# Graph attention with layer norm: no dummy matmuls on TensorE, q's first chunk by halves of the tokens

### What does this kernel compute?

```python
q, k, v = (heads(x @ W + b) for W, b in ((Wq, bq), (Wk, bk), (Wv, bv)))
scores = jnp.einsum('bhqd,bhkd->bhqk', q, k) / math.sqrt(32)
scores = jnp.where(adj[:, None] == 0, -jnp.inf, scores)
attn = jax.nn.softmax(scores, axis=-1)
out = jnp.einsum('bhqk,bhkd->bhqd', attn, v)
y = x + (out.transpose(0, 2, 1, 3).reshape(b, s, 512) @ Wo + bo)
return (y - mean(y)) / sqrt(var(y) + 1e-5)        # over the last axis
```

### Which lines change?

The warm-up and the dummies in `project_first` go. q's chunk 0 has a function of its own, `first_q_chunk`, which goes by halves of the tokens and, within them, of the columns for the two products with the hi part of the weights; VectorE makes the pieces for it in `first_pieces`, with x's lo part by halves of the tokens. The number of `x_lo_ready` counts rises by one for it. The lists of VectorE, ScalarE and GpSimd are put in another order, and the store of pair 0 is issued behind the last transposing DMA.

```diff
-    WARM_UP = 14
-    WARM_UP_COLS = 104
-    RAMP_COLS = 160
+        def x_lo_count(g, c):
+            return g * CH + c + HG
...
             transpose_across(4)
-            store(0)
             transpose_across(5)
             transpose_across(6)
             transpose_across(7)
+            store(0)
...
 (ScalarE, the end of its list)
             copy_diagonal(7)
-            normalise(2)
             sum_squares(3)
             sum_squares(4)
             attention_hi(6)
-            normalise(3)
+            normalise(2)
             attention_hi(7)
             sum_squares(5)
+            normalise(3)
             normalise(4)
             bring_in_square_root()
...
+            def first_pieces():
+                for i, cols in enumerate(in_parts("q", 0)):
+                    ts = slice(i * HOST_GN, (i + 1) * HOST_GN)
+                    dve.wait_ge(w_part_in("q", 0, i), 16)
+                    nc.vector.tensor_copy(w_hi["q"][:, 0, cols], staged["q"][:, 0, cols]).then_inc(w_hi_ready["q"], 1)
+                    dve.wait_ge(x_hi_ready, i + 1)
+                    nc.vector.tensor_tensor(x_lo[:, 0, 0, ts], x_raw[:, 0, 0, ts], x_hi[:, 0, 0, ts].bitcast(F32),
+                                            ALU.subtract).then_inc(x_lo_ready, 1)
+                weight_lo("q", 0)
...
 (VectorE, the start of its list)
-            weight_hi("q", 0)
-            weight_lo("q", 0)
-            split_lo(0, 0)
+            first_pieces()
             weight_lo("k", 0)
+            weight_hi("q", 1)
             split_lo(0, 1)
-            weight_hi("q", 1)
             weight_lo("q", 1)
-            weight_hi("q", 2)
             weight_lo("k", 1)
-            weight_hi("q", 3)
-            weight_lo("q", 2)
             weight_lo("k", 2)
             split_lo(0, 2)
+            weight_hi("q", 2)
+            weight_lo("q", 2)
             split_lo(0, 3)
+            weight_hi("q", 3)
+            weight_lo("k", 3)
             weight_lo("q", 3)
...
+            def first_q_chunk():
+                for g in range(HG):
+                    ts = slice(g * HOST_GN, (g + 1) * HOST_GN)
+                    for part, cols in enumerate(in_parts("q", 0)):
+                        ms = range(cols.start // P, cols.stop // P)
+                        pe.wait_ge(x_hi_ready, g + 1)
+                        pe.wait_ge(w_hi_ready["q"], part + 1)
+                        for m in ms:
+                            nc.tensor.matmul(ps_r[:, m, ts], w_hi["q"][:, 0, m * P:(m + 1) * P], x_hi[:, 0, 0, ts],
+                                             start=g == 0, stop=False)
+                        pe.wait_ge(x_lo_ready, g + 1)
+                        for m in ms:
+                            nc.tensor.matmul(ps_r[:, m, ts], w_hi["q"][:, 0, m * P:(m + 1) * P], x_lo[:, 0, 0, ts],
+                                             start=False, stop=False)
+                pe.wait_ge(w_lo_ready["q"], 1)
+                for m in range(CH):
+                    nc.tensor.matmul(ps_r[:, m, :], w_lo["q"][:, 0, m * P:(m + 1) * P], x_hi[:, 0, 0, :],
+                                     start=False, stop=False)
...
-            for _ in range(WARM_UP):
-                nc.tensor.matmul(ps_r[:1, 0, :WARM_UP_COLS], nc.const_aps.tensor(0.0, [P, 1]),
-                                 nc.const_aps.tensor(0.0, [P, WARM_UP_COLS]), start=True, stop=True)
-            for c in range(CH - 1):
+            first_q_chunk()
+            project_first("k", ps_s, 0)
+            for c in range(1, CH - 1):
                 project_first("q", ps_r, c)
                 project_first("k", ps_s, c)
```

More of the change, by code:

```diff
@@ L302, in _ @@
                 load_weight("v", Wv, c)
-            sp.wait_ge(x_lo_ready, CH)
+            sp.wait_ge(x_lo_ready, x_lo_count(0, CH - 1))
             for c in range(CH):
@@ L381, in _ @@
             shift(0)
+            divide(0)
             shift(1)
-            divide(0)
-            divide(1)
             shift(2)
@@ L387, in _ @@
             shift(3)
+            divide(1)
+            divide(2)
             add_output_bias(1)
             add_output_bias(2)
-            divide(2)
             add_output_bias(3)
             add_output_bias(4)
+            divide(3)
             add_output_bias(5)
-            divide(3)
+            add_output_bias(6)
             shift(4)
             shift(5)
-            add_output_bias(6)
             add_output_bias(7)
+            negate_mean(0)
             divide(4)
-            negate_mean(0)
             negate_mean(1)
             inverse_deviation(0)
+            divide(5)
             shift(6)
-            divide(5)
             shift(7)
+            inverse_deviation(1)
+            negate_mean(2)
             divide(6)
-            negate_mean(2)
-            inverse_deviation(1)
             divide(7)
+            negate_mean(3)
             inverse_deviation(2)
-            negate_mean(3)
             negate_mean(4)
@@ L513, in _ @@
             split_hi(1, 0)
+            weight_hi("k", 3)
             split_hi(1, 1)
-            split_hi(1, 2)
             weight_hi("v", 0)
             weight_hi("v", 1)
+            split_hi(1, 2)
             split_hi(1, 3)
-            weight_hi("k", 3)
+            weight_hi("v", 2)
             q_to_sbuf(0)
+            weight_hi("o", 0)
+            weight_hi("o", 1)
             q_to_sbuf(1)
             q_to_sbuf(2)
[L523 to L526, removed]
             q_to_sbuf(3)
             k_to_sbuf(4)
+            weight_hi("v", 3)
             weight_hi("o", 2)
+            k_to_sbuf(5)
+            exponential(0)
             weight_hi("o", 3)
-            exponential(0)
-            k_to_sbuf(5)
             exponential(1)
@@ L535, in _ @@
             q_to_sbuf(5)
-            q_to_sbuf(6)
             k_to_sbuf(6)
             exponential(2)
+            q_to_sbuf(6)
+            exponential(3)
             copy_diagonal(0)
-            exponential(3)
-            copy_diagonal(1)
             q_to_sbuf(7)
             k_to_sbuf(7)
+            copy_diagonal(1)
+            copy_diagonal(2)
             attention_hi(0)
             attention_hi(1)
+            copy_diagonal(3)
             exponential(4)
-            copy_diagonal(2)
             exponential(5)
-            copy_diagonal(3)
             sum_squares(0)
+            sum_squares(1)
             attention_hi(2)
@@ L553, in _ @@
             normalise(0)
+            copy_diagonal(4)
             exponential(6)
-            sum_squares(1)
-            copy_diagonal(4)
             exponential(7)
+            sum_squares(2)
             copy_diagonal(5)
-            sum_squares(2)
             normalise(1)
@@ L626, in mask_scores @@
                     dve.wait_ge(no_edge_ready, 1)
-                    dve.wait_ge(x_lo_ready, GROUPS * CH)
+                    dve.wait_ge(x_lo_ready, x_lo_count(GROUPS - 1, CH - 1))
                 if p == 2:
@@ L696, in normalise_last_first_half @@
                                         rstd[:, LAST:], ALU.subtract, ALU.mult).then_inc(last_normed, 1)
-            weight_hi("q", 0)
-            weight_lo("q", 0)
-            split_lo(0, 0)
+            first_pieces()
             weight_lo("k", 0)
+            weight_hi("q", 1)
             split_lo(0, 1)
-            weight_hi("q", 1)
             weight_lo("q", 1)
-            weight_hi("q", 2)
             weight_lo("k", 1)
-            weight_hi("q", 3)
-            weight_lo("q", 2)
             weight_lo("k", 2)
             split_lo(0, 2)
+            weight_hi("q", 2)
+            weight_lo("q", 2)
             split_lo(0, 3)
+            weight_hi("q", 3)
+            weight_lo("k", 3)
             weight_lo("q", 3)
+            split_lo(1, 0)
             weight_lo("v", 0)
-            transpose_biases()
-            mark_missing_edges()
-            split_lo(1, 0)
             split_lo(1, 1)
-            weight_lo("k", 3)
             split_lo(1, 2)
@@ L723, in _ @@
             first_k_to_sbuf(1)
-            weight_lo("o", 0)
+            transpose_biases()
+            mark_missing_edges()
             first_k_to_sbuf(2)
             first_k_to_sbuf(3)
-            weight_lo("v", 2)
+            weight_lo("o", 0)
             weight_lo("o", 1)
@@ L731, in _ @@
             find_max(0)
+            weight_lo("v", 2)
             find_max(1)
+            sum_rows(0)
             weight_lo("o", 2)
             weight_lo("o", 3)
-            sum_rows(0)
             mask_scores(2)
-            sum_rows(1)
             weight_lo("v", 3)
             find_max(2)
+            transpose_blocks(0)
             mask_scores(3)
             find_max(3)
-            transpose_blocks(0)
-            v_to_sbuf(0)
+            sum_rows(1)
             sum_rows(2)
             transpose_blocks(1)
+            v_to_sbuf(0)
             sum_rows(3)
@@ L752, in _ @@
             v_to_sbuf(2)
+            transpose_blocks(3)
             find_max(5)
+            v_to_sbuf(3)
             attention_lo(0)
```

(26 more changed lines are left out.)

### What did one profiled run look like?

How to read it: one execution, slowest core, us unless ns; L and a number is a source line. 1 busy time by engine, 2 the same in 40 slices (tenths; PEclk the granted TensorE clock), 3 DMA queues, 4 the chain that set the end, 5 groups by cost and what they waited for, 6 DMA issues and landing times.

```text
span 114.9 us, 3402 instructions; the slowest of 8 cores (113.5 to 114.9 us)
## 1 busy us (share of the span) xinstructions
PE 107.4 (93%) x1454; PEld 86.5 (75%) x1454; DVE 78.6 (68%) x113; ACT 65.5 (57%) x107; POOL 50.0 (44%) x59
## 2 busy tenths in 40 slices
PE   7689999999999999999999999999999999899930
PEld 5445888888887888888888788878888887678920
DVE  0175338098939999997836988998997853505471
ACT  4141625369450075259880079936699559984961
POOL 1000000000000775779999699358987730061430
PEclk9999999999999999999999999999999999999996
DMA  2699899981000079898320022300026112442225
GB/s 88 177 234 249 294 305 261 362 251 70 0 6 0 6 86 66 126 371 300 86 69 6 0 56 68 72 0 6 6 69 181 27 27 70 110 173 91 91 91 183
DMA packets 9183, 13.60 MB, mean 118 GB/s; under 512 B 1360, under 2 KB 3920, under 8 KB 9168
## 3 DMA queue, kind: packets, MB, share of 16 engines
q1 hardware_dynamic: 8736, 12.99, 41.9%
q10 hardware_dynamic: 432, 0.39, 1.0%
HBM read 9.18 MB, written 2.10 MB: 98 GB/s over the span
## 4 chain that ended last, share of the span: by engine, by line
PE 84%; DMA 6%; SPq 5%; DVE 1%; issue 1%; ACT 1%; ACTq 0%
PE ps_r L798 14%; PE ps_r L799 13%; PE ps_r L800 13%; PE ps_r L914 6%; PE ps_r L918 6%; PE ps_r L915 6%; PE ps_s L878 5%; SPq L271 4%; DMA x_raw<-in_xT 4%; PE ps_r L897 4%; PE ps_r L813 3%; PE ps_r L818 3%; PE ps_r L823 3%; PE ps_s L813 3%; PE ps_s L818 2%; PE ps_s L823 2%
## 5 line engine op out<-in xcount | busy, mean ns | idle before, releaser
L342 POOL TENSOR_TENSOR x_raw<-x_raw,row_max 128x1024 f32<-128x1024 f32 x8 | 15.6, 1960 | 38.1 <-DVE row_max L639 38.1
L464 ACT COPY w_stage<-w_stage 32x512 f32<-32x512 f32 x32 | 19.7, 616 | 3.2 <-PE ps_r L897 2.3
L349 POOL TENSOR_TENSOR x_raw<-x_raw,row_inv 128x1024 f32<-128x1024 f32 x8 | 15.6, 1947 | 5.3 <-DVE row_inv L645 5.3
L914 PE MATMUL ps_r<-wo_hi,oT_hi 128*128 128x512 f32 (+1 forms) x36 | 13.2, 373 | 0.0
L454 ACT ACTIVATE x_raw<-x_raw 128x1024 f32<-128x1024 f32 x8 | 8.5, 1062 | 8.1 <-POOL x_raw L342 8.0
L915 PE MATMUL ps_r<-wo_lo,oT_hi 128*128 128x512 f32 (+1 forms) x36 | 12.9, 367 | 0.0
L798 PE MATMUL ps_r<-wv_hi,x_hi 128*128 128x512 f32 x32 | 12.9, 404 | 0.0
L799 PE MATMUL ps_r<-wv_lo,x_hi 128*128 128x512 f32 x32 | 12.5, 390 | 0.0
L800 PE MATMUL ps_r<-wv_hi,x_lo 128*128 128x512 f32 x32 | 12.5, 389 | 0.0
L633 DVE TENSOR_TENSOR x_raw<-ps_s,no_edge 128x1024 f32<-128x1024 f32 x8 | 9.5, 1204 | 3.3 <-PE ps_s L878 3.3
L655 DVE STREAM_TRANSPOSE w_stage<-x_raw 128x1024 f32<-128x1024 f32 x8 | 9.8, 1219 | 2.3 <-POOL x_raw L349 2.3
(11 more groups left out here) (84 smaller groups left out, 232.8 us busy)
## 6 DMA issues: line engine op xcount, KB each, us to landing
resid<-in_x SPq DMA_DIRECT2D x4, 512.0 KB, 12.0
w_stage<-w_stage SPq DMA_DIRECT2D x32, 64.0 KB, 2.0
x_raw<-in_xT SPq DMA_DIRECT2D x7, 256.0 KB, 8.2
out<-resid SPq DMA_DIRECT2D x7, 256.0 KB, 2.2
w_stage<-in_Wk SPq DMA_DIRECT2D x4, 256.0 KB, 8.1
w_stage<-in_Wv SPq DMA_DIRECT2D x4, 256.0 KB, 7.7
x_raw<-in_Wo SPq DMA_DIRECT2D x4, 256.0 KB, 5.5
w_stage<-in_Wq SPq DMA_DIRECT2D x3, 256.0 KB, 8.5
```

The lines of the kernel that those rows point to most:

```text
L342: nc.gpsimd.tensor_tensor(scores[p % SB], scores[p % SB], row_max[:, p % SB, :].unsqueeze(2).to_broadcast([P, HEADS, NODES]), ALU.subtract ...
L349: nc.gpsimd.tensor_tensor(scores[p % SB], scores[p % SB], row_inv[:, p % SB, :].unsqueeze(2).to_broadcast([P, HEADS, NODES]), ALU.mult).th ...
L464: nc.scalar.copy(probsT[p % 2][quadrant(b, h), h], blocksT[p % 2][quadrant(b, h), h]).then_inc(diag_copied, 1)
L914: nc.tensor.matmul(bank, hi[:, c], w_hi["o"][:, c, cols], start=c == 0, stop=False)
```

### What were the times without the change?

| | |
|---|---|
| time, median of 3 runs | 117.05 us (116.85 to 117.38) |
| the profiled execution | 116.69 us |
| its span, slowest core | 114.9 us (cores 113.5 to 114.9) |
| TensorE busy | 107.4 us, 93% |
| VectorE, ScalarE, GpSimd busy | 78.6, 65.5, 50.0 us |
| TensorE's share of the chain of waits | 84% |
| mean granted clock of TensorE, by core | 0.988 to 0.999 |

### Did it help?

New time over old: 1.0155, so slower.

| | before | after |
|---|---|---|
| median, both timed in turn | 117.19 us | 119.18 us |
| range of six runs | 116.85 to 117.87 | 118.75 to 121.29 |
| span of the profiled execution, slowest core | 114.9 us (core 6) | 117.3 us (core 3) |
| spans of the eight cores | 113.5 to 114.9 | 114.4 to 117.3 |
| TensorE busy, slowest core | 107.4 us | 105.0 us |

The ratio is 1.0155 with an interval of 1.0118 to 1.0192: the change costs about 1.8 us. The ratios leave out executions in which one die took longer at a lower clock, or which took over 1.5% more than the kernel's fastest; medians and ranges hold them.

What follows compares the result with a forecast made beforehand. TensorE was taken to bound the kernel, so head changes reach the end. Head -2.0 - 0.4 + 1.9 = -0.5 us, tail up to +0.2, middle neutral: about -0.4 us, giving 116.6 us, range 115.6 to 117.8.

Steps and rivals of the forecast that it cites:

- the 0.5 us that was forecast for it: Head, q's first chunk: -2.0 us for dummies, -0.4 for early products, +1.9 for the lower clock, together -0.5 us.
- The dummies and the slow products beside them cost 2.0 us, which go: First 24 products of q and k: three pairs of dummies (1.1 us) and the slower pace beside them go, -2.0 us.
- Four half-width products run early and save 0.4 us: Head: q's first half of the columns is ready at 3.85 us, four half-width products run before 6 us, -0.4 us.
- The lower clock level lasts until about 10 us and costs 1.9 us: Head without warm-up: real products run at half pace until about 10 us, 3.8 us of work lose 1.9 us.
- The late normalise costs up to 0.2 us: ScalarE's end: a normalise moved behind the last oT_hi adds 0.8 us where 0.64 us of waiting was left; up to +0.2 us.
- The reordered lists are neutral in the middle, as TensorE shows no wait there: Middle of the kernel: TensorE shows no wait, so the reordered splits were expected to change nothing.
- The way to the other side: the lower level lasts to 13 us, 118.0 us: Head: lower clock level until about 13 us loses 3.4 us instead of 1.9, time 118.0 us; slower overall had chance 0.23.

### Why was the prediction wrong?

The prediction was 116.6 us, a gain of 0.4 us; measured were 119.18 us and a loss of 1.55%. The largest cause that the runs show is not the missing dummies but the new order of the engines' lists that came with them: it cost 0.9 us on the mean core, 0.70 us of it by one late normalise at the end and about 0.2 us in the middle. With the changed lists and the old head (dummies, undivided first chunk and all) the kernel was still 0.77% slower than before (interval 0.46 to 1.09%). With the one normalise put back in the changed kernel the ratio to the kernel before was 0.9986 (0.9946 to 1.0026), from six of its ten runs; the median of all ten was 0.3% above. That 0.9 us is all of the loss when the changed kernel was timed again (0.61%, 0.8 us of span) and about half of it in the first comparison. The other part is the head, the work on q's first chunk: it did not give the 0.5 us that was forecast for it to the slowest core, whose time is the kernel's. In the first profile it cost that core 0.58 us.

- **The dummies and the slow products beside them cost 2.0 us, which go.** They did go. Net of the slower clock the mean core is the better for it: with the same lists, spans averaged 114.78 us with the new head and 115.37 us with the old one, a gain of 0.6 us where 0.5 us was forecast. In the first profile even the mean core gained nothing: it began chunk 1 at 13.0 us, and at 12.9 us before. The slowest core of each run, 116.01 against 116.07 us, had nothing of it: it lay 1.2 us behind the mean core with the new head and 0.7 us with the old one.
- **Four half-width products run early and save 0.4 us.** They ran, at 3.9 to 4.5 us, on every core. On the cores where Wq's second half landed late (a cast at 5.7 to 6.3 us) they were followed by a pause. The prediction's 5.76 us for both second halves was x's; on the same core VectorE could cast Wq's only at 5.95 us.
- **The lower clock level lasts until about 10 us and costs 1.9 us.** This step failed for the core that counts. 10 us is right as the mean of the eight cores (10.3 us in the first profile, by the spacing of the products), but it was a single number for all of them. Four products taking 1.71 us, instead of 0.91, show the lower level; it ended at 8.4 us on the fastest core and near 12 us on the two slowest. On the slowest core dense work began at 6.66 us, 0.4 us later than in the kernel before, and some 5 us of it ran at half pace: by these figures an estimated loss of about 2.5 us instead of the 1.9 us of the sum. Chunk 1 there started at 14.29 us instead of 13.71, where the sum had it 0.5 us earlier than before. A late landing costs a pause; whether it delays the clock's rise too is not settled. The level rose at 10.1 to 12.2 us on the four cores with a late second half of Wq and at 8.4 to 9.7 us on the four others, but when the kernel ran again it rose at 10.5 us on the one late core and at 10.3 and 10.7 us on two that were not late. With the 14 warm-up dummies alone put back, the six cores that kept their clock started chunk 1 at 11.5 us in the mean, against 13.0 us in the changed kernel and 12.9 us before. The Trainium skill, "TensorE: Matmul & The Clock Gate", Part 1, states that TensorE runs at 1.2 GHz until it has been busy for a while and that the point of the rise depends on when the work meets the activity monitor; the traces agree in so far as the rise came after several microseconds of products, at 8.4 to 12.2 us from core to core in the first profile.
- **The late normalise costs up to 0.2 us.** This step failed in its mechanism: the wait that was to absorb the added work absorbed none of it, and the normalise cost 0.70 us on every core. The 0.64 us of idle time before the last normalise was taken for room. But that wait is for GpSimd, which waits for the squares that ScalarE itself makes earlier in the same list, so it moves along with the list. The true room was the 1.6 us of idle time *ahead* of the last oT_hi (ScalarE's rounded copy of the last attention output), and the change took work out of exactly that place. With this normalise moved back alone, the time from the end of the last attend to the end of the span fell from 14.0 to 13.3 us.
- **The reordered lists are neutral in the middle, as TensorE shows no wait there.** They cost about 0.2 us: from chunk 1 to the last but one attend the eight cores took 86.2 us in the mean instead of 85.9. GpSimd's division ahead of pair 1's shift delayed an exponential on ScalarE, two copies of q stood behind it, and TensorE waited for the bank of one of them, at 50.4 us on the slowest core, and on all eight in the first profile. A busy TensorE before a change tells nothing of the room that the others have.
- **The way to the other side: the lower level lasts to 13 us, 118.0 us.** The slowest core came close to it (near 12 us). But this sum, too, had only 0.2 us for the lists, where they cost 0.9 us, and its 118.0 us is 1.2 us short of what was measured.

What stays open: on the slowest core 0.86 us more went into the wait for the last transposed probabilities. Over eight cores the stretch from the last but one attend's start to the last one's end grew from 2.0 to 2.4 us in the mean, 2.3 us when the changed kernel ran again, and with the old head 2.1 us. So it goes with the new head rather than with the lists, but why is not shown. Nor was it isolated why the loss was 1.55% in the first comparison and 0.61% when it was repeated. In the first profile the second half of Wq was late on four cores and chunk 1 began at up to 14.6 us; in the second it was late on one core, which began chunk 1 at 14.0 us. That fits the larger loss, but two profiles don't prove it.

### What carries over to other kernels?

When idle time ahead of an instruction is to absorb added work, follow what it waits for: if the chain leads back to the same engine's own list, there is no room. In a kernel on eight cores, cost a change at the head for the slowest core and not for the mean: here both the landing of the data and the rise of the clock varied by some 2 to 4 us from core to core. And a change that removes one thing and reorders four lists is two changes; putting the old head under the new lists priced them apart, 0.9 us for the lists and, on the slowest core, nothing for the head in that set of runs.

### What did the runs show of the hardware?

With the 14 warm-up dummies ahead of the new first chunk, and no dummies among its products, 11 of 12 runs (of two kernels) had pairs of neighbouring cores with a mean granted clock of 0.82 to 0.83, and the kernel took 127 to 128 us. In the two profiles the clock of these cores fell to 0.81 at about 10 us and stayed there. With the same warm-up, the old first chunk and its three dummies under the same lists, no core's mean clock was below 0.984 in any of ten runs; nor was it in any of 16 runs of the changed kernel, which has no warm-up. Warming the clock first and then going straight into dense products was the slowest of the four heads that were tried. Which of the two differences keeps the clock up, the dummies among the products or the undivided chunk, wasn't tried. The Trainium skill, "TensorE: Matmul & The Clock Gate", Part 1, tells of a peak-current limiter that takes a die to 13/16 of the clock once three of its cores run dense matmuls. The ratio agrees with the 0.81 of the windows; its extent does not: here it took pairs of cores while the others ran as densely at 0.99 to 1.00, and the kernel before, dense on all eight cores, was not touched.

With all dummies gone from the kernel before, TensorE stopped inside blocks of 128 small score products on five of eight cores: for 0.9 to 1.7 us in one block and, on four of them, for 2.0 to 2.2 us after 93 products of the next, with nothing in the profile to release it. What it waited for isn't known. On two of these cores the granted clock then read 0.50 for some microseconds, with full products 0.43 us apart. In the first products of the changed kernel the same spacing of 0.43 us stood beside a granted clock of 1.00, so that column alone doesn't tell the level; the spacing of the products does.
